# Routing tokens to experts: tiles fetch their rows from a sorted list, in place of a scatter ahead of the loop

## What was changed

The norm stage writes each token's row twice to DRAM, once for each of its two entries, in the order of the tokens. Routing works out for each entry the place in the sorted list, as a group of 128 and a line in it. In 128 steps VectorE makes a one-hot matrix by line (times the entry's number), GpSimd one by group, and TensorE adds their product into one bank; the sum is the sorted list of entries, 128 lines by 156 groups. In the expert loop GpSimd fetches the 512 rows of a tile with four indirect loads by that list, two tiles ahead in its own order, and stores the results by the same list. The filling with blank rows and the scatter ahead of the loop are gone.

```diff
+            @block.sync
+            def _(sp):
+                sp.dma_start(m.rows_in[0:1, :], m.dram["ident"][0:1, :]).then_inc(kept, 16)
+                sp.dma_start(m.rows_in[2 * T + 1:2 * T + 2, :], m.dram["ident"][0:1, :]).then_inc(kept, 16)
+                for c in range(NCH):
+                    sp.wait_ge(kept, 32 * (c + 1))
+                    done(sp, dve_ht, c)
+                    both = m.rows_in[1 + 2 * c * CH:1 + 2 * (c + 1) * CH, :].rearrange("(k p w) f -> w p k f", p=P, w=2)
+                    for which in range(2):
+                        sp.dma_start(both[which], rows[:, c % 4]).then_inc(kept, 16)
...
-            sp.dma_start(m.rows_in[:, :], m.dram["blank"]).then_inc(cleared, 16)
-            sp.wait_ge(cleared, 16)
...
+            placed = done[0]
+            for n in range(2 * NT):
+                if n >= 4:
+                    dve.wait_ge(pe_done, NUMBERED + n - 3)
+                done[0] += 1
+                nc.vector.tensor_scalar(at_line[:, n % 4, :], lines, line[:, n:n + 1], entry[:, n:n + 1],
+                                        ALU.is_equal, ALU.mult).then_inc(step, 1)
...
+            for n in range(2 * NT):
+                pe.wait_ge(step, placed + n + 1)
+                pe.wait_ge(pool_group, n + 1)
+                nc.tensor.matmul(ps_list[:, 0:GROUPS], at_line[:, n % 4, :], at_group[:, n % 4, :],
+                                 start=(n == 0), stop=(n == 2 * NT - 1)).then_inc(pe_done, 1)
...
+            pool.wait_ge(step, placed)
+            for n in range(2 * NT):
+                if n >= 4:
+                    pool.wait_ge(pe_done, NUMBERED + n - 3)
+                nc.gpsimd.tensor_scalar(at_group[:, n % 4, :], groups, group[:, n:n + 1], None, ALU.is_equal).then_inc(pool_group, 1)
...
-            sp.wait_ge(scattered, 2 * NT * 16)
             for j in range(NTILES):
-                done(sp, pe_x, j - 3)
-                done(sp, dve_to, j - 3)
-                rows = m.rows_in[j * SLOTS:(j + 1) * SLOTS, :].rearrange("(p k) f -> p k f", k=KT)
-                sp.dma_start(x_rows[:, j % 3], rows).then_inc(loaded[j % 3], 16)
...
-            for t in range(NT):
-                for which in range(2):
-                    nc.gpsimd.indirect_dma_start(m.rows_in[:, :], bass.IndirectOffsetOnAxis(ap=m.place[:, which, t:t + 1], axis=0),
-                                                 m.xs[:, t, :], None).then_inc(scattered, 16)
-            for j in range(NTILES):
-                done(pool, dve_to, j)
+            def fetch(j):
+                done(pool, pe_x, j - 3)
+                done(pool, rows_ready, j - 1, KT * 16)
+                for k in range(KT):
+                    nc.gpsimd.indirect_dma_start(x_rows[:, j % 3, k, :], None, m.rows_in[:, :],
+                                                 bass.IndirectOffsetOnAxis(ap=m.rows[:, j * KT + k:j * KT + k + 1], axis=0)).then_inc(rows_ready, 16)
+
+            def put(j):
                 done(pool, dve_y, j)
                 for k in range(KT):
-                    nc.gpsimd.indirect_dma_start(m.rows_out[:, :], bass.IndirectOffsetOnAxis(ap=target[:, j % 2, k:k + 1], axis=0),
+                    nc.gpsimd.indirect_dma_start(m.rows_out[:, :], bass.IndirectOffsetOnAxis(ap=m.rows_to[:, j * KT + k:j * KT + k + 1], axis=0),
                                                  y_rows[:, j % 2, k * P:(k + 1) * P], None).then_inc(stored[j % 2], 16)
+
+            fetch(0)
+            fetch(1)
+            for j in range(NTILES):
+                if j + 2 < NTILES:
+                    fetch(j + 2)
+                put(j)
...
             def turn_rows(j):
-                pe.wait_ge(loaded[j % 3], (j // 3 + 1) * 32)
+                pe.wait_ge(loaded[j % 3], (j // 3 + 1) * 16)
+                done(pe, rows_ready, j, KT * 16)
```

More of the change, by code:

```diff
@@ L32 @@
 NTILES = (2 * T + E * (SLOTS - 1)) // SLOTS
-ROWS = NTILES * SLOTS
 NT = T // P
 HPARTS = (P, P, HID - 2 * P)
-ROUTE_COLS = 2 * P + E * T // SLOTS + E * E + NTILES + NT
-ROW = D + 2
+GROUPS = NTILES * KT
+ROUTE_COLS = 2 * P + E * T // SLOTS + E * E + NTILES + 2 * NT + P + 2 * GROUPS
 LORA_D, LORA_R, LORA_U = 100, 4, 50
@@ L211, in run_norm_phase @@
         if mode == EXPERTS_IN:
-            pe_ht, pe_gate, dve_ht = sem("pe_ht"), sem("pe_gate"), sem("dve_ht")
+            pe_ht, pe_gate, dve_ht, kept = sem("pe_ht"), sem("pe_gate"), sem("dve_ht"), sem("kept")
+            rows = sb("rows", [P, 4, KT, D])
         if mode == LAST:
@@ L226, in at @@
                 part(c)
+        if mode == EXPERTS_IN:
+            @block.sync
[8 more added lines that the diff above has]
+                        sp.dma_start(both[which], rows[:, c % 4]).then_inc(kept, 16)
+                sp.wait_ge(kept, 32 * (NCH + 1))
         if mode == LAST:
@@ L322, in take_rows @@
                 done(dve, pe_ht, c)
-                nc.vector.tensor_copy(m.xs[:, c * KT:(c + 1) * KT, 0:D],
-                                      ps_ht[c % 2][:].rearrange("p (k f) -> p k f", k=KT)).then_inc(dve_ht, 1)
+                if c >= 4:
+                    dve.wait_ge(kept, 32 * (c - 2))
+                nc.vector.tensor_copy(rows[:, c % 4], ps_ht[c % 2][:].rearrange("p (k f) -> p k f", k=KT)).then_inc(dve_ht, 1)
             def add(c):
@@ L472, in run_attention @@
             "dve_mx", "dve_mh", "dve_m", "dve_q2", "dve_high", "dve_hl", "dve_on", "dve_x"))
-        act_st, act_p, act_ln, act_inv, act_op, pool_v, pool_p, pool_go, cleared = (sem(k) for k in (
-            "act_st", "act_p", "act_ln", "act_inv", "act_op", "pool_v", "pool_p", "pool_go", "cleared"))
+        act_st, act_p, act_ln, act_inv, act_op, pool_v, pool_p, pool_go = (sem(k) for k in (
+            "act_st", "act_p", "act_ln", "act_inv", "act_op", "pool_v", "pool_p", "pool_go"))
         block = ctx.enter_context(nc.Block())
@@ L616, in _ @@
             turns(pe, turn)
-        @block.sync
-        def _(sp):
-            sp.dma_start(m.rows_in[:, :], m.dram["blank"]).then_inc(cleared, 16)
-            sp.wait_ge(cleared, 16)
         @block.scalar
@@ L771, in run_gate @@
         sem = lambda name: ctx.enter_context(nc.semaphore("gate_" + name))
-        ps_slot, ps_count, ps_total = (ctx.enter_context(nc.psum_tensor(f"gate_ps{k}", [P, CH], F32)) for k in range(3))
+        ps_slot, ps_count, ps_total, ps_list = (ctx.enter_context(nc.psum_tensor(f"gate_ps{k}", [P, CH], F32)) for k in range(4))
         logits, work, key, first, second, prob, chosen, slot = (sb(k, [P, NT, E]) for k in (
@@ L779, in run_gate @@
         upto = sb("upto", [P, E, E])
-        step, exp_in, exp_out, picked, pe_c, dve_c, pe_s, loaded = (sem(k) for k in (
-            "step", "exp_in", "exp_out", "picked", "pe_c", "dve_c", "pe_s", "loaded"))
+        place, group, line = sb("place", [P, 2 * NT]), sb("group", [P, 2 * NT]), sb("line", [P, 2 * NT])
+        at_line, at_group = sb("at_line", [P, 4, P]), sb("at_group", [P, 4, GROUPS])
+        step, exp_in, exp_out, picked, dve_c, pe_done, pool_group, loaded = (sem(k) for k in (
+            "step", "exp_in", "exp_out", "picked", "dve_c", "pe_done", "pool_group", "loaded"))
+        number_f, unused = sb("number_f", [P, NTILES]), sb("unused", [P, GROUPS])
+        COUNTED, NUMBERED, ROUND, placed = 1, 2, float(3 * 2 ** 22), 0
         block = ctx.enter_context(nc.Block())
@@ L790, in run_gate @@
         number = at(c0 + E * T // SLOTS + E * E, NTILES)
-        token = at(c0 + E * T // SLOTS + E * E + NTILES, NT)
+        c1 = c0 + E * T // SLOTS + E * E + NTILES
+        entry, lines, groups, spare = at(c1, 2 * NT), at(c1 + 2 * NT, P), at(c1 + 2 * NT + P, GROUPS), at(c1 + 2 * NT + P + GROUPS, GROUPS)
         @block.sync
@@ L802, in _ @@
             nc.scalar.activation(prob[:], work[:], ACT.Exp).then_inc(exp_out, 1)
[L804 to L818, removed]
         @block.vector
         def _(dve):
+            nonlocal placed
             done = [0]
@@ L839, in _ @@
             pick(logits, first)
-            nc.vector.tensor_scalar(m.xs[:, :, D], inv[:], -1.0, float(E), ALU.mult, ALU.add)
             nc.vector.tensor_tensor(work[:], logits[:], over(red), ALU.subtract).then_inc(exp_in, 1)
@@ L850, in _ @@
             then(nc.vector.tensor_tensor(prob[:], prob[:], over(inv), ALU.mult))
-            dve.wait_ge(pe_c, 1)
+            dve.wait_ge(pe_done, COUNTED)
             nc.vector.tensor_copy(counts[:], ps_count[:].rearrange("p (k n) -> p k n", k=4)).then_inc(dve_c, 1)
@@ L860, in _ @@
                 then(nc.vector.tensor_reduce(m.share[:, which, :], key[:], AX.X, ALU.add))
-            dve.wait_ge(pe_s, 1)
+            dve.wait_ge(pe_done, NUMBERED)
             dve.wait_ge(loaded, 32)
@@ L873, in _ @@
                 then(nc.vector.tensor_tensor(key[:], slot[:], mask[:], ALU.mult))
-                then(nc.vector.tensor_reduce(red[:], key[:], AX.X, ALU.add))
-                then(nc.vector.tensor_copy(m.place[:, which, :], red[:]))
```

(62 more changed lines are left out.)

## The program it belongs to

```python
logits = xt @ Wg.T
scores = jax.nn.softmax(logits, axis=-1)
w, idx = jax.lax.top_k(scores, TOPK)                  # TOPK = 2, E = 8
w = w / (w.sum(axis=-1, keepdims=True) + 1e-20)
cw = jnp.zeros((T, E), xt.dtype).at[jnp.arange(T)[:, None], idx].add(w)
h = jax.nn.silu(jnp.einsum('td,ehd->teh', xt, W1)) * jnp.einsum('td,ehd->teh', xt, W3)   # 352 hidden
out = jnp.einsum('teh,edh->ted', h, W2)
y = jnp.einsum('te,ted->td', cw, out)
```

## The kernel as it stood

| what | value |
|---|---|
| median of three runs | 3103.84 us (3102.19 to 3104.80) |
| the profiled execution | 3102.75 us, span 3100.7 us |
| TensorE matmul busy | 2628.8 us, 85% of the span |
| TensorE weight load busy | 1702.5 us, 55% |
| VectorE busy | 2156.7 us, 70% |
| ScalarE busy | 2090.8 us, 67% |
| GpSimd busy | 1934.5 us, 62% |

### Profiler output for the unedited kernel

The page is one execution under the profiler, slowest core; times in us unless marked ns, Lnnn a source line. Parts: engine busy times, 40 slices in busy tenths (PEclk is TensorE's granted clock), DMA queues, the critical chain, the costliest instruction groups (busy, mean ns, idle before and its releaser), DMA issues. The chain is left out here.

```text
span 3100.7 us, 55928 instructions
## 1 busy us (share of the span) xinstructions
PE 2628.8 (85%) x16304; PEld 1702.5 (55%) x16304; DVE 2156.7 (70%) x7607; ACT 2090.8 (67%) x3472; POOL 1934.5 (62%) x2944
## 2 busy tenths in 40 slices
PE   6788888888750079997579999999999999999976
PEld 4455555555540045554446666666666666666643
DVE  5577777777560023333978888888888888888858
ACT  2377777777310022221179999999999999999974
POOL 1155555555317734443168888888888888888852
PEclk9799999999755589998589999999999999999997
DMA  2400000000001133333200000000000000000001
GB/s 91 135 1 0 0 0 0 0 0 1 1 19 52 51 124 117 124 126 98 75 21 1 4 9 4 9 4 9 1 11 1 4 9 4 9 1 1 1 1 55
DMA packets 38082, 90.95 MB, mean 29 GB/s; under 512 B 7419, under 2 KB 17425, under 8 KB 37457
## 3 DMA queue, kind: packets, MB, share of 16 engines
q1 hardware_dynamic: 28784, 69.78, 6.9%
q0 software_dynamic: 9088, 18.76, 1.8%
HBM read 65.58 MB, written 33.32 MB: 32 GB/s over the span
## 5 line engine op out<-in xcount | busy, mean ns | idle before, releaser
L677 POOL TENSOR_SCALAR_AFFINE_SELECT probs<-probs 128x128 f32<-128x128 f32 (+1 forms) x1024 | 335.0, 362 | 345.5 <-ACT probs L647 345.4
L1221 PE MATMUL blk_bank<-h,wb 128*128 128x512 f32 x1024 | 520.5, 592 | 0.0
L86 DVE TENSOR_SCALAR z<-blk_bank,blk_mv,blk_rstd 128x128 f32<-128x128 f32 x1024 | 348.6, 401 | 66.4 <-POOL blk_rstd L1381 60.7
L1302 ACT ACTIVATE h<-blk_bank,wb 128x512 f32<-128x512 f32 x512 | 324.0, 686 | 0.6 <-PE blk_bank L1171 0.5
L1021 DVE TENSOR_TENSOR ex_hid<-ex_ps,ex_act_s 128x512 f32<-128x512 f32 (+1 forms) x117 | 80.7, 690 | 333.9 <-PE ex_ps L964 299.7
L1169 PE MATMUL blk_bank<-xb_high,wa_high 128*128 128x512 f32 x384 | 302.5, 788 | 12.2 <-POOL xb_low L1337 9.8
L647 ACT ACTIVATE probs<-ps_ks 128x768 f32<-128x768 f32 x256 | 207.3, 810 | 132.0 <-PE ps_ks L511 131.8
L718 DVE TENSOR_REDUCE mx<-ps_qs 128x4 f32<-128x768 f32 x256 | 243.9, 953 | 60.6 <-PE ps_qs L511 54.2
L946 POOL DMA_INDIRECT rows_out<-ex_y_rows,ex_target x156 | 149.3, 957 | 213.7 <-DVE ex_target L1027 173.6
L1377 POOL TENSOR_TENSOR y<-g,x 128x512 f32<-128x512 f32 x128 | 166.0, 1297 | 99.0 <-ACT g L1307 99.0
L551 PE MATMUL ps_pv<-probs,v_aug 128*32 128x192 f32 x2048 | 219.7, 335 | 0.2 <-POOL probs L677 0.2
(11 more groups left out here) (228 smaller groups left out, 8042.5 us busy)
## 6 DMA issues: line engine op xcount, KB each, us to landing
ex_w<-in_w_exp SPq DMA_DIRECT2D x39, 544.0 KB
rows_in<-in_blank SPq DMA_DIRECT2D x1, 10140.0 KB, 34.2
ex_x_rows<-rows_in SPq DMA_DIRECT2D x39, 260.0 KB
ex_back<-rows_out SPq DMA_DIRECT2D x16, 512.0 KB, 3.9
wb<-in_wb SPq DMA_DIRECT2D x8, 581.0 KB, 3.8
X<-in_x SPq DMA_DIRECT2D x16, 256.0 KB, 2.7
out<-X SPq DMA_DIRECT2D x16, 256.0 KB, 2.0
rows_out<-ex_y_rows,ex_target POOLq DMA_INDIRECT x156
```

Of the source, the lines that this page charges most:

```text
L86: ins = nc.vector.tensor_scalar(z[:, s], ps[:, s], ln.mv[:, k, 0:1], ln.rstd[:, k:k + 1], ALU.subtract, ALU.mult)
L677: return nc.gpsimd.affine_select(probs[:, slot, :, cols], probs[:, slot, :, cols], [[0, 2], [pattern, n]], ALU.is_ge, 0.0, base=base, chan ...
L1221: mm = nc.tensor.matmul(ps_f[:], weights_b(n)[:, D + FF + j * P:D + FF + (j + 1) * P], h[:, n % 2, j, :], start=(j == 0), stop=(j == 3))
L1302: nc.scalar.activation(h[:, n % 2, j, :], ps_h[j][:], ACT.Gelu_apprx_tanh, bias=bias_b(n, 3 + j)).then_inc(act_h[j], 1)
```

## Forecast, written ahead of the run

GpSimd's indirect stores bound the kernel ahead of the loop; TensorE was 95% busy in it. A ring makes the loop 807 us against 346: 460 lost, 75 won, 385 net, a little taken off: 3470 us, range 3340 to 3580.

## Measured

New time over old: 1.112, so slower.

The changed kernel takes 3448.93 us (median of four runs, 3448.18 to 3450.79) against 3103.02 us for the kernel before, run beside it: a ratio of 1.112, 95% interval 1.1105 to 1.1132. It is 346 us slower. Of the four executions of the kernel with extra products, further down, one took 7521.87 us at a mean granted clock of 0.497; it stands in that kernel's median, but what is read from that kernel rests on the other three (3374.96 to 3379.28 us).

What follows compares the result with a forecast made beforehand.

Steps and rivals of the forecast that it cites:

- a ring: Expert loop: fetch j+3 stands behind put j, TensorE turns j+2 before multiplying down j; nothing overlaps, 18.2 us per tile.
- The issues on the ring: Expert loop: GpSimd issues four stores and four fetches per tile, 8 x 1.28 = 10.2 us.
- Landing: Expert loop: fetched rows take about 1.5 us to land after the issues, in each tile's round.
- TensorE's part and its clock: Expert loop: 6.5 us from turn through copy to first store, plus some 2.5 us for bursts beginning at half clock.
- The loop as a whole: Expert loop: 20.7 x 39 = 807 us against 39 x 8.9 = 346, so 460 us lost.
- the clock term: Expert loop: TensorE bursts begin at half clock, some 2.5 us per tile; at full clock throughout the kernel would take 3370.
- The stage ahead of the loop: Ahead of the expert loop: 165 us of scatter go, one-hot steps, copies and two first fetches take 90, gain 75.
- The other side: Expert loop: fetches run far enough ahead that only issues bound it, 398 us; 52 lost, 75 won, about 3080; faster 0.03.

## Afterwards

### Why the prediction was right

The prediction held: 3470 us was forecast, with a range of 3340 to 3580, and 3448.93 us was measured. The main cause is a ring in the program order. GpSimd fetches the rows of tile j+2, then waits for the results of tile j to store them, and only then fetches tile j+3; TensorE turns (transposes) the rows of tile j+2 before it multiplies tile j down. So each fetch waits for a store, that store waits for TensorE, and TensorE waits for the fetch before. The number that shows it: with each store moved behind one more fetch, and all transfers kept, the kernel took 3079.68 us in place of 3448.93.

The Trainium skill says in "PSUM — Partial Sum Buffer", section "Engine vs sequencer instructions", that the queues of ScalarE, VectorE and GpSimd are strict first-in, first-out. The trace agrees: GpSimd sat idle 399.5 us over 39 waits for the copied results, with the next fetches behind the waiting store. In one round these fetches, whose buffer was free, needed only that the rows of the fetch before had landed; that was so by 1259.22 us, and they started at 1273.25 us, after the stores.

Point by point:

- **The issues on the ring.** Eight indirect transfers at 1.28 us, 10.2 us, were forecast for each tile; 9.9 us were measured from the first start to the last end. With two of the four fetches replaced by a plain load the kernel took 3325.6 us, and the round fell by 3.3 us, of which these two issues are 2.5.
- **Landing.** Forecast 1.5 us from the end of the last issue to TensorE's start, measured 1.55 in a usual round (1277.99 to 1279.54) and 3.7 us in the last round (1773.93 to 1777.63). The Trainium skill says in "Perfetto Trace Analysis", section "DMA Instruction — SWDGE (GPSIMD)", that the end which the profiler shows for such an instruction is that of writing the descriptors and not of moving the data. The trace agrees: the last issue ends at 1277.99 us and the rows can be used 1.55 us later, so this term has to be added to the instruction's time.
- **TensorE's part and its clock.** Forecast 5.8 us at full clock, 0.7 us to the first store and 2.5 us more for bursts that begin at half clock; measured 8.6 us for TensorE's part and 0.3 us to the store, so the clock costs 2.8 us in a usual round. With extra products in TensorE's idle time the granted clock in the loop rose from 0.75 to 0.99, its part fell to 5.8 us, the usual round to 17.55 us and the kernel to 3377.65 us.
- **The loop as a whole.** Forecast 807 us against 346, 460 lost; measured 791 against 363, 428 lost. A round was 20.3 us and not 20.7, which is 16 us. The other 17 us are an oversight: 39 rounds of 8.9 us leave out the filling and draining of the old loop, which lasted 363.0 us from its first load to the first read-back. The new loop has ends too, 8.7 us before TensorE turns the first rows and 28.6 us from its last turn on, but its first two rounds took only 6.5 and 8.6 us, and 39 rounds of 20.3 us come to its 791 us all the same. The forecast's sum gave about 3489 us; it was taken down to 3470 on the ground that the clock term was the softest. That step went the right way by luck, as the clock term came out larger than forecast, 2.8 us against 2.5.
- **The stage ahead of the loop.** A gain of 75 us was forecast, 79 us were measured (165.7 us became 86.5). That they lie so near is luck. The forecast's 90 us hold the two first fetches, about 10 us, which the measured 86.5 us leave to the loop, so that some 80 us stand against 86.5. And the step was sized by TensorE at half clock, 0.58 us, but TensorE had a clock of 0.97 there, and GpSimd, busy 83 of 83 us, set the pace at 0.65 us a step with its comparison of 156 columns.
- **The other side.** Had only the issues bound the loop, about 3080 us was forecast. With the ring opened by the order alone the kernel took 3079.68 us: the gain was in the change all along, and one position in GpSimd's program hid it. That loop still lasts 60 us longer than the old one (422.7 against 363.0 us), as GpSimd issues eight transfers for each tile, and the shorter stage ahead pays 82 us (first row transfer at 1011.9 in place of 1093.9 us). The forecast had 52 and 75 us for these two, so that the near equality of the totals is in part luck.

### What to carry to other kernels

When a prefetch and a store go through one engine's queue, write down what the store waits for and follow it back: if that needs the last prefetch, the two have closed a ring; the three row buffers of this loop did not help against it. The sign in the profile is that every engine's busy share falls at once and that two engines each wait for the other for most of the round. The cure can be free: putting the store one prefetch later, with no buffer added, moved this kernel from 11% slower than the kernel before to 0.8% faster.

### What the runs showed of the hardware that was not expected

Fetches of the last four tiles land later. From issue to landing the usual round shows 2.4 to 2.7 us (median 2.5), and the 16 fetches from 1700 us on, in the kernel after:

```profile
L976 POOL DMA_INDIRECT ex_x_rows<-rows_in,ex_rows_of x16: 940/952/989, 1703.9 to 1773.0; - x16
DMA to landing us min/median/max: 3.5/4.0/4.7
```

Four earlier tiles land late too (medians 2.9 to 3.6 us, up to 4.1), and so does the first tile (4.0 to 5.0 us).

By the program, unused places of the list hold 0, so that in a tile without entries all 512 places name the same row; tiles at the end of the list can be such, and the last tile of an expert can be so in part. That reading one row over and over is what takes longer is argued from this and not shown; the first tile stands at the head of the list, where no unused places are to be expected, so its late rows may have another cause. The cause stays open. In a serial loop late rows show at once: the last five rounds took 21.4 to 22.5 us in place of 20.3.

The second surprise is the price of GpSimd's comparison. GpSimd makes a 128 x 156 comparison with one scalar for each line every 0.65 us, back to back (its records, which overlap, show a median of 0.70 us), while VectorE makes a 128 x 128 comparison with a product in 0.41 us at the same time: 4.2 against 3.2 ns for each column.
